# A store of pooled sums issued two half-steps later in SyncE's order (spectral and scan block, 4 images of 256 x 256 x 256, one core)

## The chip, the cores and the metric

The kernel runs on one core of one Trainium2 chip. The metric is the device time of one execution in microseconds (us), smaller being better. TensorE is PE, VectorE is DVE, ScalarE is ACT, GpSimd is POOL. SyncE (SP) computes nothing here: it waits on semaphores and issues transfers, in the order in which the program writes them.

## The reference

The input x is 4 images of 256 channels and 256 x 256 points in float32. Two layers follow each other. Cut to what matters:

```python
# layer 0
xp  = einsum('bchw,mc->bmhw', x, w_in)               # 256 -> 16 channels
fs  = fft2(xp); enh = fs * gain                      # gain from angle and radius
x   = x + einsum('bmhw,cm->bchw', ifft2(enh).real, w_out)
# layer 1
y = group_normalise(x)                               # mean and variance of one image
y = mean over 2x2 points of y                        # 128 x 128 points are left
y, gate = split(einsum('oc,bchw->bohw', w_in1, y))
y = silu(depthwise_conv3x3(y))
rows, cols = scans of y along rows and along columns, both ways
y = 0.5 * (rows + cols) * sigmoid(gate)
out = x + resize_bilinear(einsum('oc,bchw->bohw', w_out1, y))
```

The pooled sums that this case is about are the sums over 2 x 2 points of the input x. They are formed while x passes through the chip the first time, kept in device memory (`pool_d`), and read back twice in the scan layer of their image.

## The kernel before, in words

**Stages.** The four images go through a list of stages that all engines follow: A (the first pass over x of image 0), B (the Fourier part of image 0), then for each image b a stage D (convolution, gates and scans of image b) and a stage E (the output of image b). Stage D of image b also makes the first pass over image b+1, and stage E of image b also holds the Fourier part of image b+1. So the first pass, which the change touches, runs alone in A and beside the scans in D of images 0, 1 and 2; D of the last image has none. At the end of a stage all engines meet (`phase`).

**The first pass.** An image is 64 halves `a`, two for each of 32 pairs `p` (16 rows of the image, first 128 and then the other 128 channels). A half is a 1 MB load into one of six slots of `ring` (line 383). DVE adds its rows (line 1018) and then its columns (line 1027, which counts up `pool_done`) into `pooled[p % 2]`, two buffers, so the columns of the even half of pair p+2 first wait until the store of pair p has landed (`pool_out0` or `pool_out1`). ACT squares each half (line 737). PE projects a pair once both halves are there (line 561) and ACT stores the projection. A slot is free again when DVE, ACT and, for the pair, PE are done with it; SP then loads the half six places later.

**SyncE's order.** `half_step(b, a)` is SP's share of half a. At an even half it calls `load_upto`, which issues the load of half a+4 once its slot is free. At an odd half it first waits for `pool_done` of that same half, issues the 0.5 MB store of the pair's pooled sums (line 403), and then calls `load_upto` for half a+4. In stage A, `load_basis` and two very small moves (`move_rowb`, `fetch_rowb`) stand among the half-steps.

**Stage D** has 71 steps. In the row part (steps 0 to 31) SP's order in each step is: load the pooled sums of image b that `low` will use (line 470, behind `low_ps`, which PE counts up), every fourth step a load from `ps_d` (line 476), the store of a row scan's sums (`store_sum`, line 480, which waits for the merge of seven steps back, line 1236 on DVE), and then the half-steps of the next image, one for each step. In the column part (steps 36 to 67) there are no sum stores, and 32 halves are spread over the 36 steps from 32 on. Row scan 30 is stored in step 37, row scan 31 in step 38. PE's share of a step is the gates' matmuls (661, 664), the convolution's (680), `low` (643, 645) and at an odd half the projection (561).

**The turn from rows to columns.** The gate's tanh (line 870 on ACT) begins in step 36. It writes the buffers `rst` from which the row sums are stored, so its first two instances wait until every even, or every odd, row sum has landed:

```python
if j < 2:
    act.wait_ge(s[f"sum_out{q}"], 256 * (b + 1))
```

All that ACT does afterwards, the gates of the column scans (837 to 840), the squares and the projection's copy among it, stands behind that wait in ACT's order.

Of the kernel before, what the change touches and what calls it, by code (L numbers as in the profile page):

```python
# [133 lines left out]
SLOTS = 6  # L134
# [45 lines left out]
def build(nc, B, x, out, t):  # L180
    ctx = ExitStack()
    with ctx:
# [3 lines left out]
        def scratch(name, shape, dt=F32):  # L186
            return nc.dram_tensor(name, shape, dt, kind="Internal").ap()
# [3 lines left out]
        pool_d = scratch("pool_d", [B, 32, P, 1024])  # L191
# [63 lines left out]
        def zv(a, n):  # L255
            return Z[:, a:a + n]
        vert = [zv(q * 1024, 1024) for q in range(2)]
        pooled = [zv(2048 + q * 1024, 1024).rearrange("p (h n) -> p h n", h=2) for q in range(2)]
# [48 lines left out]
        s = {n: ctx.enter_context(nc.semaphore(n)) for n in names.split()}  # L307

        order = stages(B)
        uses, use_of = [], {}  # L310
# [36 lines left out]
        def _(sp):  # L347
# [21 lines left out]
            def load_upto(u):  # L369

                while nxt[0] <= min(u, len(uses) - 1):
                    n, q = nxt[0], nxt[0] % SLOTS
                    if n >= SLOTS:
                        kind, b, i = uses[n - SLOTS]
                        if kind == "A":
                            sp.wait_ge(s["pool_done"], 64 * b + i + 1)
                            sp.wait_ge(s["square_done"], 64 * b + i + 1)
                            sp.wait_ge(s["proj_ps"], 32 * b + i // 2 + 1)
                        else:
                            sp.wait_ge(s[f"x_out{q}"], 16 * stored[n - SLOTS])  # L380
                    kind, b, i = uses[n]
                    p, h = divmod(i, 2)
                    sp.dma_start(ring[:, q, :], x[b, h * P:(h + 1) * P, p * 2048:(p + 1) * 2048]).then_inc(s[f"x_in{q}"], 16)
                    nxt[0] += 1
# [6 lines left out]
            def fetch_rowb():  # L391
                sp.wait_ge(s["rowb_out"], 16)
                sp.dma_start(yv(1024, P * CM)[0:1, :].rearrange("o (m l) -> o m l", l=P), rowb_d.rearrange("(o l) m -> o m l", o=1),
                             allow_slow_non_contiguous=True).then_inc(s["rowb_in"], 16)

            def half_step(b, a):

                p, e = divmod(a, 2)
                if e == 0:
                    load_upto(use_of["A", b, a] + SLOTS - 2)  # L400
                else:
                    sp.wait_ge(s["pool_done"], 64 * b + a + 1)
                    sp.dma_start(pool_d[b, p], pooled[p % 2].rearrange("p h n -> p (h n)")).then_inc(s[f"pool_out{p % 2}"], 16)
                    load_upto(use_of["A", b, a] + SLOTS - 2)

            def load_image(b, c):
                if c >= 4:
# [35 lines left out]
            for k, (kind, b, other) in enumerate(order):  # L443
                if kind == "A":
                    for a in range(64):
                        half_step(b, a)
                        if a % 2 and 2 <= a // 2 + 2 < GCHUNKS:
                            load_basis(a // 2 + 2)
                        if a == 2 * GCHUNKS + 5:
                            move_rowb()  # L450
                        if a == 2 * GCHUNKS + 13:
                            fetch_rowb()
                    for q in range(2):
                        sp.wait_ge(s[f"pool_out{q}"], 256 * (b + 1))
# [8 lines left out]
                if kind == "D":  # L463
# [22 lines left out]
                    for step in range(STEPS):  # L486
                        j = step + 1 if step + 1 < 32 else step - 3 if step + 1 >= ROWSTEPS else None
                        if j is not None and 2 <= j < 64:
                            load_pooled(j)
                            if j % 4 == 3 and 8 <= j + 1 < 64:  # L490
                                load_stack((j + 1) // 4)
                        if 0 <= step - 7 < 32:
                            store_sum(step - 7)
                        if other is not None:
                            for a in halves_in_layer(step):
                                half_step(other, a)
# [852 lines left out]
```

## Time and profile before

| | |
|---|---|
| median of 3 runs | 4376.05 us (4375.13 to 4378.26) |
| the profiled execution | 4369.08 us, its span 4367.3 us |
| PE / DVE / ACT / POOL busy | 85% / 76% / 40% / 9% of the span |
| issued by SP in `ring`, each 1024 KB | 512 transfers |
| stores of pooled sums, each 512 KB | 128 |

The span runs from the first to the last instruction; the profiled execution's own time is 1.8 us longer. Shares of busy time are averages over stages with different limits, so the stages have to be read one by one. The memory side moved 299 GB/s over the span.

### The profile page before, as it was taken

The page shows a single profiled execution, that of the slowest core. Times are in us where ns is not written, and L with a number is a line of the kernel's source. Part 1 is how long each engine was busy: PE and PEld are TensorE (multiplying, and loading weights), DVE is VectorE, ACT ScalarE, POOL GpSimd, SP SyncE. Part 2 cuts the span into 40 slices and gives each one's busy share as a digit, 9 for nine tenths or more (in the row PEclk, how much of TensorE's full clock was granted, in tenths as well). Part 3 has the DMA queues.
Part 4 walks back from the last instruction along what each step waited for, and adds up shares of the span by engine and source line. Part 5 has one row for each costly group of instructions (what it writes and reads, how often), then busy time and mean ns, then how long its engine had stood idle before and what let it go on. Part 6 is the DMA issues. An engine that isn't in the chain of part 4 may idle for free.

```text
span 4367.3 us, 39835 instructions
## 1 busy us (share of the span) xinstructions
PE 3701.0 (85%) x12644; PEld 1590.4 (36%) x12644; DVE 3340.4 (76%) x4760; ACT 1745.5 (40%) x2430; POOL 404.6 (9%) x428
## 2 busy tenths in 40 slices
PE   4448599887899979986899879988799879997888
PEld 1116333322454323322455323322355424432322
DVE  3445489897887769987788759989688757898776
ACT  4543177784111047686111027778111005573000
POOL 0000000002111100001112100000212100002231
PEclk7559899998999989998999989999899989999999
DMA  9991488798999988798899998889899993356999
GB/s 342 328 323 50 144 280 279 278 358 298 329 334 339 370 302 280 268 343 313 313 336 341 349 340 281 272 316 352 298 335 334 335 344 107 120 188 247 407 411 403
DMA packets 322877, 1308.84 MB, mean 300 GB/s; under 512 B 43254, under 2 KB 45046, under 8 KB 224366
## 3 DMA queue, kind: packets, MB, share of 16 engines
q1 hardware_dynamic: 190574, 870.02, 56.5%
q10 hardware_dynamic: 132096, 436.28, 26.4%
q8 instruction: 104, 1.70, 0.2%
q14 instruction: 103, 0.84, 0.1%
HBM read 840.57 MB, written 465.58 MB: 299 GB/s over the span
## 4 chain that ended last, share of the span: by engine, by line
PE 55%; DMA 17%; ACT 9%; DVE 9%; issue 6%; ACTq 2%; SPq 2%; POOL 1%; DVEq 0%; POOLq 0%
PE bank L709 14%; PE bank L680 10%; PE bank L643 6%; PE bank L712 4%; DMA ring<-in_x 4%; DMA Z<-gate_d 4%; PE bank L661 3%; PE bank L664 3%; PE bank L561 2%; PE bank L593 2%; DMA Y<-proj_d 2%; PE bank L601 2%; PE bank L574 2%; PE bank L583 2%; ACT Z L737 2%
## 5 line engine op out<-in xcount | busy, mean ns | idle before, releaser
L709 PE MATMUL bank<-Z,wup 128*128 128x512 f32 x2048 | 971.9, 615 | 197.3 <-DVE Z L1278 101.4
L1298 DVE TENSOR_TENSOR ring<-ring,bank 128x1024 f32<-128x1024 f32 x512 | 601.7, 1216 | 282.1 <-PE bank L712 255.5
L643 PE MATMUL bank<-Z,wpool 128*128 128x512 f32 x1024 | 515.2, 628 | 167.7 <-DMA Z<-ps_d 85.3
L709 PEld LDWEIGHTS bank<-Z,wup 128*128 128x128 f32 x2048 | 386.3, 194 | 683.0 <-issue 514.1
L737 ACT ACTIVATE Z<-ring 128x2048 bf16<-128x2048 f32 x256 | 487.5, 1904 | 145.6 <-DMA ring<-in_x 54.9
L680 PE MATMUL bank<-Y,taps 128*128 128x512 f32 x1040 | 473.4, 597 | 4.3 <-ACT Y L854 4.3
L939 POOL TENSOR_TENSOR Y<-Y,Z 128x512 f32<-128x512 f32 x128 | 169.2, 1322 | 3140.8 <-DMA Z<-gate_d 3140.8
L1018 DVE TENSOR_TENSOR Z<-ring 128x1024 f32<-128x1024 f32 x256 | 312.6, 1221 | 167.8 <-DMA ring<-in_x 159.2
L561 PE MATMUL bank<-ring,wproj 128*32 128x512 f32 x2048 | 303.2, 711 | 86.1 <-DMA ring<-in_x 65.3
L643 PEld LDWEIGHTS bank<-Z,wpool 128*128 128x128 f32 x1024 | 197.7, 198 | 473.7 <-issue 361.2
L661 PE MATMUL bank<-Y,wscan 128*128 128x512 f32 x512 | 309.0, 686 | 18.3 <-ACT Y L851 18.3
L1220 DVE TENSOR_TENSOR_SCAN Z<-Z 128x516 f32<-128x516 f32 x256 | 312.5, 1221 | 0.0
L1213 DVE TENSOR_TENSOR_SCAN Z<-Z 128x516 f32<-128x516 f32 x256 | 310.1, 1211 | 0.0
L664 PE MATMUL bank<-Y,wscan 128*128 128x512 f32 x512 | 299.7, 667 | 1.2 <-DVE Z L1208 1.1
L712 PE MATMUL bank<-Z,wxe 32*128 32x512 f32 x2048 | 298.7, 653 | 0.0
L1201 DVE SCALAR_TENSOR_TENSOR Z<-Y,vec,Z 128x512 f32<-128x512 f32 x384 | 288.0, 750 | 2.8
L680 PEld LDWEIGHTS bank<-Y,taps 128*128 128x128 f32 x1040 | 189.7, 188 | 273.9 <-issue 265.5
L1208 DVE SCALAR_TENSOR_TENSOR Z<-bank,vec,Z 128x512 f32<-128x512 f32 x256 | 191.0, 746 | 76.1 <-ACT Z L840 76.1
L837 ACT ACTIVATE Z<-bank,vec 128x512 f32<-128x512 f32 x256 | 174.9, 683 | 150.3 <-PE bank L661 79.5
L1201 DVE SCALAR_TENSOR_TENSOR Z<-Y,vec,bank 128x512 f32<-128x512 f32 x128 | 94.8, 741 | 178.6 <-PE bank L680 178.6
L854 ACT ACTIVATE Y<-bank,stat 128x512 f32<-128x512 f32 x128 | 99.6, 778 | 302.7 <-PE bank L645 302.7
L839 ACT ACTIVATE Z<-Z,cols 128x512 f32<-128x512 f32 x256 | 184.8, 722 | 8.3
(163 smaller groups left out, 4282.1 us busy)
## 6 DMA issues: line engine op xcount, KB each, us to landing
ring<-in_x SPq DMA_DIRECT2D x512, 1024.0 KB, 8.2
out<-ring ACTq DMA_DIRECT2D x256, 1024.0 KB, 8.9
Z<-pool_d SPq DMA_DIRECT2D x256, 512.0 KB, 5.1
pool_d<-Z SPq DMA_DIRECT2D x128, 512.0 KB, 3.9
proj_d<-Z ACTq DMA_DIRECT2D x128, 256.0 KB, 5.3
sum_d<-Z SPq DMA_DIRECT2D x128, 256.0 KB, 4.4
gate_d<-Z ACTq DMA_DIRECT2D x128, 256.0 KB, 6.0
Z<-sum_d ACTq DMA_DIRECT2D x128, 256.0 KB, 5.8
```

The costliest lines, as they stand in the source:

```text
L561: last = mm(bank[32 * k:32 * k + 32, 7, :], wproj[:, h, :], src[:, k * 512:(k + 1) * 512], start=h == 0, stop=h == 1)
L643: mm(dst, wpool[:, h, o * P:(o + 1) * P], pl[j % 2][:, h, :], start=h == 0, stop=False)
L661: mm(bank[:, 2 + q, :], wscan[:, 2 * col, :], rhs, start=True, stop=True).then_inc(s["z_ps"], 1)
L664: mm(bank[:, 4 + q, :], wscan[:, 2 * col + 1, :], rhs, start=True, stop=True).then_inc(s["v_ps"], 1)
L680: last = mm(bank[:, i % 2, :], taps[:, n, :], rhs, start=n == 0, stop=n == len(TE_TAPS) - 1, skip_group_check=i >= 2)
L709: mm(bank[:, 2 * pair[e] + m, :], wup[:, h * P:(h + 1) * P], up[p % 2][:, a:a + 512], start=True, stop=False)
L712: last = mm(bank[:, 2 * pair[r // 2] + r % 2, :], wxe[g32, p % 2, h * P:(h + 1) * P], xe_c[p // 2 % 2][g32, :], start=False, stop=True)
L737: A(junk, src, ACT.Square, accum_out=sum_xx[b % 2][:, a:a + 1]).then_inc(s["square_done"], 1)
L1018: tt(vr, xr[:, :, 0, :], xr[:, :, 1, :], ALU.add).then_inc(s["ve_pool"], 1)
L1201: stt(rows4(conv[i % 2]), src, dw[:, tap:tap + 1], rows4(acc), ALU.mult, ALU.add).then_inc(s["ve_conv"], 1)
L1220: v.tensor_tensor_scan(out=fsc[q][:, 0:SCAN], data0=keep[q][:, 0:SCAN], data1=take[q][:, 0:SCAN], initial=0.0, op0=ALU.mult, op1=ALU.add)
L1298: tt(xv, xv, bank[:, 2 * pair:2 * pair + 2, :].rearrange("p k n -> p (k n)"), ALU.add).then_inc(s["added"], 1)
```

## The change

The store becomes a function of its own. `half_step` always issues its load first; at the odd half of pair p it then stores pair p-1, whose sums were finished two halves earlier. The last odd half stores its own pair too. The bytes moved, the number of transfers and all work on the other engines stay as they are.

```diff
+            def store_pooled(b, p):
+                sp.wait_ge(s["pool_done"], 64 * b + 2 * p + 2)
+                sp.dma_start(pool_d[b, p], pooled[p % 2].rearrange("p h n -> p (h n)")).then_inc(s[f"pool_out{p % 2}"], 16)
+
             def half_step(b, a):
 
                 p, e = divmod(a, 2)
-                if e == 0:
-                    load_upto(use_of["A", b, a] + SLOTS - 2)
-                else:
-                    sp.wait_ge(s["pool_done"], 64 * b + a + 1)
-                    sp.dma_start(pool_d[b, p], pooled[p % 2].rearrange("p h n -> p (h n)")).then_inc(s[f"pool_out{p % 2}"], 16)
-                    load_upto(use_of["A", b, a] + SLOTS - 2)
+                load_upto(use_of["A", b, a] + SLOTS - 2)
+                if e == 1 and p:
+                    store_pooled(b, p - 1)
+                if a == 63:
+                    store_pooled(b, p)
```

## Rows read from the trace of the kernel before

**Rows 1.** Stretches: from:to, length, busy of PE, PEld, DVE, ACT, POOL, clock, DMA share, GB/s

```profile
0.00:270.00 270.00, 126.42 (x1288) 40.99 (x1292) 107.84 (x195) 132.23 (x156) 0.20 (x4) 0.63 1.01 333
560.00:800.00 240.00, 240.00 (x738) 95.07 (x737) 225.96 (x314) 178.34 (x247) 0.00 (x0) 1.00 0.82 278
850.00:1030.00 180.00, 152.00 (x457) 49.58 (x456) 163.28 (x198) 157.85 (x215) 0.00 (x0) 0.95 0.95 351
```

**Rows 2.** Waits of SP's queue over the whole span: total us, times, longest

```profile
SPq L403 <- DVE Z L1027: 629.8, 123, 18.5
```

**Rows 3.** SP's order of time around an odd half, row part of stage D

```profile
607.81 0.32 SPq L470 DMA_DIRECT2D Z<-pool_d  x1
608.17 0.43 SPq L480 DMA_DIRECT2D sum_d<-Z  x1
610.39 0.32 SPq L403 DMA_DIRECT2D pool_d<-Z  x1
610.82 0.37 SPq L383 DMA_DIRECT2D ring<-in_x  x1
```

**Rows 4.** DVE's order of time behind it (start, length, idle before)

```profile
617.55 0.70 DVE L1027 SCALAR_TENSOR_TENSOR Z<-Z 128x512 f32<-128x512 f32 x1
...
622.26 0.75 DVE L1201 SCALAR_TENSOR_TENSOR Z<-Y,vec,bank 128x512 f32<-128x512 f32 x1 [0.46 <-PE bank L680]
```

**Rows 5.** Issues in 610.7:611: size, us from issue to landing

```profile
ring<-in_x SPq DMA_DIRECT2D x1, 1024.0 KB, 7.5
pool_d<-Z SPq DMA_DIRECT2D x1, 512.0 KB, 3.4
```

**Rows 6.** Issue at 791.00, right behind a store issued at 790.57

```profile
ring<-in_x SPq DMA_DIRECT2D x1, 1024.0 KB, 5.8
```

**Rows 7.** SP's order of time at the turn from rows to columns

```profile
814.86 0.32 SPq L403 DMA_DIRECT2D pool_d<-Z  x1
...
815.70 0.78 SPq L470 DMA_DIRECT2D Z<-pool_d  x1
...
821.58 0.32 SPq L480 DMA_DIRECT2D sum_d<-Z  x1
826.36 0.32 SPq L403 DMA_DIRECT2D pool_d<-Z  x1
826.79 0.37 SPq L383 DMA_DIRECT2D ring<-in_x  x1
827.20 0.75 SPq L470 DMA_DIRECT2D Z<-pool_d  x1
827.99 0.46 SPq L480 DMA_DIRECT2D sum_d<-Z  x1
```

**Rows 8.** PE's and DVE's order of time there

```profile
824.33 1.98 PE L643 MATMUL bank<-Z,wpool 128*128 128x512 f32 x4 [2.34 <-DMA Z<-pool_d]
...
826.25 0.69 DVE L1236 TENSOR_TENSOR Z<-Z 128x512 f32<-128x512 f32 x1
```

**Rows 9.** ACT's order of time there

```profile
837.30 0.78 ACT L870 ACTIVATE Z<-bank,stat 128x512 f32<-128x512 f32 x1 [9.44 <-DMA sum_d<-Z]
```

**Rows 10.** The sum stores issued at 827.99 and, in the last stage D, 3843.93

```profile
sum_d<-Z SPq DMA_DIRECT2D x1, 256.0 KB, 9.2
...
sum_d<-Z SPq DMA_DIRECT2D x1, 256.0 KB, 4.2
```

**Rows 11.** ACT's first line 870 in the second and the last stage D

```profile
1852.68 0.78 ACT L870 ACTIVATE Z<-bank,stat 128x512 f32<-128x512 f32 x1 [9.00 <-DMA sum_d<-Z]
...
3848.23 0.78 ACT L870 ACTIVATE Z<-bank,stat 128x512 f32<-128x512 f32 x1 [5.31 <-DMA sum_d<-Z]
```

**Rows 12.** Column part: SP's and DVE's order of time

```profile
893.40 0.32 SPq L470 DMA_DIRECT2D Z<-pool_d  x1
...
905.31 0.69 DVE L1027 SCALAR_TENSOR_TENSOR Z<-Z 128x512 f32<-128x512 f32 x1
```

**Rows 13.** The chain that ended last, where stage A gives way to B

```profile
301.13 9.04 DMA pool_d<-Z
```

## Prediction, on record before the changed kernel ran

> **What bounds the kernel now.** I read three views: the busy time by stretch, to learn which engine sets the pace where the first pass runs; SP's own waits, to learn whether the moved store holds anything up; and the order of time on SP, DVE, PE and ACT around it, with the landing of single transfers. The reader is to see three regimes [rows 1]. Stage A is bound by transfers: DMA share 1.01, PE busy 126 of 270 us. The row part of a stage D is bound by PE, busy 240 of 240 us, DVE 226. The column part has ACT (158) and DVE (163 of 180 us) nearly full and a DMA share of 0.95.
>
> SP's queue spends 629.8 us, 123 times, waiting for DVE's column sums before the store (line 403) [rows 2]. That is large, but SP is no bottleneck, and most of what stands behind this wait would wait for something else anyway. In a row step the next thing behind store and load is the load for `low`, which waits for PE. What has to be found is a place where the queue behind the store was late for an engine that sets the pace.
>
> **What the change moves.** For each odd half of a first pass (32 in A, 32 in each of three stages D) the wait on the same half's `pool_done` goes. In its place SP issues the 1 MB load of half a+4, whose slot was free long before, and then the 0.5 MB store of pair p-1, whose sums are done. Three SP positions follow: the load is earlier, everything of the next step is no longer behind DVE, and the store of a pair is about one pair later and behind one more load. The bytes and the number of issues are the same, so SP's own issue time (0.3 to 0.4 us each) is too.
>
> **Term 1, the turn from rows to columns: gain.** Here SP's wait reaches the critical engine. ACT's first line 870 stood idle 9.44 us until the last even row sum had landed, at 837.3 [rows 9]. Its data, the merge of row scan 30, was ready at 826.25 + 0.69 = 826.9 [rows 8]. SP was then held by the store of half 35 (issued 826.36), issued the 1 MB load (826.79) and the 0.5 MB load for `low` (827.20), and only then, at 827.99, the sum store, which took 9.2 us to land [rows 7, 10]. With no first pass beside it, in the last stage D, the same store took 4.2 us, and ACT's wait was 5.31 us [rows 10, 11]. So two parts can shrink: 1.1 us from data to issue, and 5.0 us of queue.
>
> After the change the load of half 39 and the store of pair 16 follow the sum store of 821.58 directly, at about 822. The load for `low` waits for PE's `low` of two scans back. That matmul waited 2.34 us for a transfer issued at 815.70, itself behind the store at 814.86 [rows 7, 8]; with that store's wait gone the transfer goes out some 6 us earlier, PE's 2.34 us disappear, `low` ends near 824.2 and the next load is issued near 824.3. The sum store goes out at 827.0. Ahead of it from 821.58 on are 0.25 + 1 + 0.5 + 0.5 MB, with itself 2.5 MB, or 2.62 million bytes. At 351 GB/s, the rate of the column part [rows 1], they need 7.5 us, to 829.1. A store and a load together (1.57 million bytes) landed 0.43 + 5.8 = 6.2 us after the store's issue [rows 6]; at the same rate 4.5 us of it are bytes, so 1.7 us are fixed: 830.8. The projection's 0.25 MB in between adds 0.7: 831.5. The floor is 827.0 + 4.2 = 831.2. I take 832.0, a gain of 5.3 us. The bounds are 827.0 + 9.2 = 836.2 (gain 1.1, if the queue is as full as before) and 831.2 (gain 6.1).
>
> Is it kept? The second of these waits, for scan 31, comes after a gate, a copy and a square on ACT, about 7 us of work, and its store is issued about 5.5 us after the first one with some 2 MB before it; it should be just in time. From there ACT sets the pace of the column part and everything follows it. The other two stages of this kind show the same: ACT idle 9.00 us in the second [rows 11], and much the same in the third. Three stages: 3 x 5.3 = 15.9 us.
>
> **Term 2, the row part: cost.** The even columns of pair p+2 on DVE wait for the store of pair p. Before, that store (610.39, landed 3.4 us later [rows 3, 5]) had a whole pair in hand. Now the store of pair p goes out after the next pair's load. At 608.17 SP issues the sum store; then come the load at 608.6 and the old pair's store at about 609.0. DVE wants the buffer at 617.55 and has 0.46 us to spare behind that, since it waits for PE at 622.26 [rows 4]; so the limit is 618.0. Ahead, issued from 607.81 on, are 0.5 + 0.25 + 1 + 0.5 MB, 2.25 MB in all. Before, the same four transfers in another order were complete at 610.82 + 7.5 = 618.3 [rows 3, 5]. If the two that move finish as much earlier as they are issued (1.8 us), the store lands at 616.5 and nobody waits. If the total is set by the DMA engines' throughput, it lands at 618.3, 0.3 us past the limit; where the projection's 0.25 MB stands between as well, at the 278 GB/s of this part [rows 1] 0.9 us more, though it may be counted in already. I take 0.6 past the limit for this end. Some 14 pairs in each of 3 stages make 42: 0.6 x 42 = 25 us at worst, as PE, which sets the pace, hangs on DVE's taps and takes. The DMA share of 0.82 in this part [rows 1] is nearer to the first case. I take 0.07 us a pair, 3 us.
>
> The Trainium skill, page "DMA: Bandwidth & Descriptors", section "Queues, rings and completion order", says that each DMA engine consumes one queue's descriptors in ring order and that the semaphore write lands only after every earlier write of that engine; by this the store cannot be seen as landed before the load ahead of it. The trace agrees so far: the store at 610.39 landed at 613.8, the load behind it at 618.3. The rule speaks against this change. By it alone the row part would cost between nothing and the 25 us above, as the load ends early or late.
>
> **Term 3, the column part: nothing.** SP issues the store after the load for `low` (893.40) and the ring load, near 894.2; DVE wants the buffer at 905.31 [rows 12]. Even with the 9.2 us of the crowded turn [rows 10] and 0.7 us for 0.25 MB more it lands at 904.1. Loads for `low` come earlier, but ACT sets the pace. If the cover fails by 1 us in each of 14 pairs of three stages, it costs 42 us; that end I leave to the slow rival.
>
> **Term 4, stage A: about nothing.** DVE now adds the even columns only after a store that stands behind two more loads, so DVE follows the transfers by one group more. DMA share 1.01 says that bytes set the time, and a full group (2.5 MB, over 6 us) is still queued when a store lands and DVE's 3 us of sums begin, so the queue doesn't run dry. At the end the last store (9.04 us from 301.13 to its landing [rows 13]) now has the last prefetch ahead of it instead of behind it: 1 MB, up to 3 us, against a load issued earlier during DVE's block of gain work. I take 0, bounds -3 and +5.
>
> **Sum.** -15.9 + 3 + 0 = -13 us. The profiled execution took 4369.08 us, its span 4367.3; it should become 4356. The median of the runs shown is 7 us above the profiled one, so I forecast a median of 4376 - 13 = 4363 us, -0.30%.
>
> **Rivals.**
> (a) The gain is hidden or handed back: the sum store moves only to the 1.1 us bound, or ACT waits again at the second scan (3 x 1.1 = 3.3 us gained), and the rows cost about 3: 4376. For it: the column part's DMA share of 0.95. Against it: ACT's 5.31 us in the stage without a first pass.
> (b) The store becomes DVE's wait in the row part. It decides when the pair's store lands later than 0.46 us past the time at which DVE wants the buffer; from 0.2 us past this limit (8 us) half of term 1 is gone, from 0.6 us it costs 25: -16 + 25 = +9, 4385. If the earlier loads also hurt term 1, it is up to 4394. For it: the old order's landing, past the limit. Against: the issue 1.8 us earlier and the idle part of the DMA engines.
> (c) The change only reorders: if all that stood behind the store also waited for PE, the time stays at 4376 within 2 us. The wait at 826.36 with the merge done at 826.9 speaks for a small share of it; the 5 us of queue against it.
>
> **Chances and range.** Forecast 50%, (a) 20%, (b) 22%, (c) 8%. About 0.2% (9 us) is what a measurement of this kernel can tell from no change. The forecast holds 4354 to 4367; I put all its 50% on faster. (a) and (c) are 28% same; (b) splits, 2% same and 20% slower. The range from 4355 to 4386 leaves out the best ends of the first and the worst of (b); the forecast's own is 4355 to 4369.
>
> **What would show it.** Right: ACT's first line 870 of the first stage D waits about 4 us for the sum instead of 9.44, and the column part begins 5 us sooner; SP's wait at the store is near nothing and its waits for PE and for slots grow; DVE's line 1027 waits for `pool_d` seldom; PE stays full in the rows, at the same matmuls for each us. Wrong: line 1027 idle for `pool_d` by tens of us, PE below full in 560:800, or a stage A longer by more than 5 us.

## The result: 0.5% faster, 1.6 to 2 times the forecast size

| | before | after |
|---|---|---|
| median, first comparison (5 runs each) | 4375.13 us | 4349.38 us (4338.92 to 4352.03) |
| ratio, with its 95% interval | 1 | 0.9946 (0.9928 to 0.9963) |
| span of the profiled execution | 4367.3 us | 4349.7 us |
| the changed kernel measured again | 4366.74 us | 4346.10 us, ratio 0.9947 (0.9935 to 0.9960) |

The medians differ by 25.8 us and, measured again, by 20.6; the two profiled spans by 17.6. A ratio is an estimate with its interval and can differ from the quotient of the two medians by up to 0.1%. The forecast was 13 us (0.30%), with a range from 4355 to 4386: the sign was right, the size was not, and the time lies below the range.

The stretches that answer to [rows 1], the column part moved by 10 us, since it begins earlier:

```profile
0.00:270.00 270.00, 131.12 (x1308) 43.89 (x1308) 113.25 (x199) 139.02 (x163) 0.20 (x4) 0.61 0.99 348
560.00:800.00 240.00, 240.00 (x735) 95.43 (x728) 226.96 (x314) 178.73 (x249) 0.00 (x0) 1.00 0.82 273
840.00:1020.00 180.00, 146.32 (x456) 46.36 (x454) 162.98 (x195) 156.65 (x212) 0.00 (x0) 0.98 0.97 349
```

The row part is as it was: PE full, DVE at 227. Stage A is not: 348 GB/s against 333, and more work done on PE, DVE and ACT. The difference shows in its first part, here from the trace of before and then of after:

```profile
50.00:100.00 50.00, 25.04 (x320) 9.75 (x320) 18.36 (x30) 24.51 (x32) 0.00 (x0) 0.64 1.01 343
```

```profile
50.00:100.00 50.00, 28.30 (x380) 11.55 (x384) 21.61 (x34) 27.06 (x33) 0.00 (x0) 0.62 1.02 385
```

The DMA share is 1.01 and 1.02, full both times, but the second moves 12% more bytes. SP's order of time there:

```profile
94.05 2.27 SPq L383 DMA_DIRECT2D ring<-in_x  x2
96.35 0.43 SPq L398 DMA_DIRECT2D pool_d<-Z  x1
96.86 0.43 SPq L363 DMA_DIRECT2D Y<-in_basis  x1
103.01 2.27 SPq L383 DMA_DIRECT2D ring<-in_x  x2
```

Two ring loads, the store, a gain basis. Before it was store, load, basis, load:

```profile
86.81 0.33 SPq L403 DMA_DIRECT2D pool_d<-Z  x1
87.24 0.59 SPq L383 DMA_DIRECT2D ring<-in_x  x1
87.87 0.44 SPq L363 DMA_DIRECT2D Y<-in_basis  x1
88.85 0.33 SPq L383 DMA_DIRECT2D ring<-in_x  x1
96.90 0.33 SPq L403 DMA_DIRECT2D pool_d<-Z  x1
```

From store to store it took 8.7 us on average between 45 and 155 us, against 9.9 before.

SP's and DVE's waits over the span, after (names as in [rows 2]; line 398 is the store now, and all later lines stand three lower):

```profile
SPq L473 <- PE bank L648: 1155.8, 240, 8.9
...
SPq L398 <- DVE Z L1030: 32.3, 25, 5.7
```

```profile
DVE Z L1030 <- DMA pool_d<-Z: 146.8, 42, 14.2
...
DVE Z L1021 <- DMA ring<-in_x: 10.5, 6, 3.6
```

SP's 629.8 us behind DVE are down to 32.3; its wait for PE's `low` rose from 937.7 to 1155.8. DVE's column sums now wait 146.8 us for the late store. Of these, 138.3 us lie in stage A. There DVE waited 159.2 us for ring loads before and waits 10.5 for them now, so most of its idleness has only changed its name.

The turn from rows to columns, which answers to [rows 7 to 9]: SP, DVE, ACT, and the landing of the sum store issued at 820.19.

```profile
815.23 0.37 SPq L383 DMA_DIRECT2D ring<-in_x  x1
815.64 0.74 SPq L398 DMA_DIRECT2D pool_d<-Z  x1
817.25 0.32 SPq L473 DMA_DIRECT2D Z<-pool_d  x1
820.19 0.32 SPq L483 DMA_DIRECT2D sum_d<-Z  x1
```

```profile
819.47 0.69 DVE L1239 TENSOR_TENSOR Z<-Z 128x512 f32<-128x512 f32 x1
```

```profile
826.07 0.78 ACT L873 ACTIVATE Z<-bank,stat 128x512 f32<-128x512 f32 x1 [4.99 <-DMA sum_d<-Z]
...
832.96 0.76 ACT L873 ACTIVATE Z<-bank,stat 128x512 f32<-128x512 f32 x1
```

```profile
sum_d<-Z SPq DMA_DIRECT2D x1, 256.0 KB, 5.8
```

The sum store goes out when its merge ends (0.03 us behind it, not 1.1) and lands in 5.8 us, not 9.2. ACT waits 4.99 us, not 9.44, and the second tanh 6.9 us later waits for nothing. The other two turns have 5.04 and 5.02 us.

The row part's store, the risk of the forecast:

```profile
618.31 0.36 SPq L383 DMA_DIRECT2D ring<-in_x  x1
618.72 0.49 SPq L398 DMA_DIRECT2D pool_d<-Z  x1
```

```profile
627.99 0.69 DVE L1030 SCALAR_TENSOR_TENSOR Z<-Z 128x512 f32<-128x512 f32 x1 [0.74 <-DMA pool_d<-Z]
```

That store landed in 9.2 us, and DVE waited 0.74 us. It is the worst of this row part: between 575 and 790 us the twelve stores of the regular pairs took 7.5 to 9.2 us and landed 0 to 1.0 us before DVE began, waits included. Over the first row part and its turn DVE waited 1.9 us for them in all; over the second and third 4.0 and 2.6, at most 1.22 us at once.

### Where the time went, stage by stage

In us, from the profiled execution of each kernel. "Half 39" is the start of DVE's row sums of that half, counted from 0. "First Fourier load" is the end of stage A, "rows" the 31 steps from DVE's first to its last first tap, "turn" from there to the first gate tanh, "columns" from it to the last.

| | half 39 | first Fourier load | rows (3 stages) | turn | columns |
|---|---|---|---|---|---|
| before | 192 | 310.3 | 253.8 each | 26.9, 26.5, 26.9 | 191.3, 191.5, 191.0 |
| after | 179 | 304.6 | 253.8 each | 22.5, 22.5, 22.5 | 190.9, 191.0, 191.0 |
| after, again | 181 | 304.5 | 253.8 each | 22.6, 22.7, 24.2 | 191.1, 191.1, 191.1 |

Stage A ends 5.8 us sooner (4.3 are left when B is over, 2.3 in the repeat), and the three turns give 12.8 us. These are 17 us, about the difference of the spans. Parts that no kernel here changes on purpose differ by as much between profiles: the start of a stage D to its first tap is 20.8 to 34.9 us, and an output stage with a Fourier part takes 502 to 514 us from its first Fourier load to the next stage D. Runs of the kernel before lay between 4358.48 and 4384.84 us, so the 3 to 9 us between these 17 and the medians can't be given to a place.

### The profile page after: what moved, and what is told of

It reads as the page before. It is cut to its first block, busy times and chain, and to the rows that moved or that the text cites. A ratio compares the mean times of both kernels' runs of the same rounds, so it can differ in the third digit from the quotient of the medians.

```text
span 4349.7 us, 39835 instructions
## 1 busy us (share of the span) xinstructions
PE 3685.7 (85%) x12644; PEld 1584.0 (36%) x12644; DVE 3336.1 (77%) x4760; ACT 1744.7 (40%) x2430; POOL 402.1 (9%) x428
## 4 chain that ended last, share of the span: by engine, by line
PE 56%; DMA 18%; DVE 9%; ACT 8%; issue 5%; ACTq 1%; SPq 1%; POOL 1%; DVEq 0%; POOLq 0%
PE bank L712 15%; PE bank L683 10%; PE bank L646 6%; DMA pool_d<-Z 5%; PE bank L715 5%; DMA Z<-gate_d 4%; PE bank L664 3%; PE bank L667 3%; PE bank L596 2%; DMA Y<-proj_d 2%; PE bank L604 2%; DMA gate_d<-Z 2%; PE bank L577 2%; PE bank L586 2%; PE bank L564 2%
## 5 line engine op out<-in xcount | busy, mean ns | idle before, releaser
L646 PE MATMUL bank<-Z,wpool 128*128 128x512 f32 x1024 | 495.4, 607 | 108.1 <-DMA Z<-ps_d 84.4
L1021 DVE TENSOR_TENSOR Z<-ring 128x1024 f32<-128x1024 f32 x256 | 312.0, 1219 | 21.3 <-DMA ring<-in_x 10.5
L1030 DVE SCALAR_TENSOR_TENSOR Z<-Z 128x512 f32<-128x512 f32 x256 | 176.4, 689 | 154.3 <-DMA pool_d<-Z 146.8
```

The costliest lines, as they stand in the source:

```text
L646: mm(dst, wpool[:, h, o * P:(o + 1) * P], pl[j % 2][:, h, :], start=h == 0, stop=False)
L1021: tt(vr, xr[:, :, 0, :], xr[:, :, 1, :], ALU.add).then_inc(s["ve_pool"], 1)
```

## The experiments

All ratios are against the kernel before on the same chip, with 95% intervals.

**The first image's pass alone.**

```diff
+                if b:
+                    if e == 1:
+                        store_pooled(b, p)
+                    load_upto(...)
+                else:
+                    ... the new order
```

> The new order in the first pass of image 0 (stage A) alone; the three first passes inside the scan stages keep the order of before. The trace of the changed kernel has stage A and B end 4.3 us earlier and the first Fourier load go out 5.8 us earlier. Theory S (the stage gains add up): 4 to 7 us faster than before, the turn waits of ACT's tanh stay at 9.0 to 9.4 us. Theory N (the 25.7 us between the medians are mostly not in the store's order but in the luck of the output stages): this kernel lies anywhere within 10 us of before, with no clear order in its stage A.

Measured: 4363.88 us against 4370.00, ratio 0.9986 (0.9971 to 1.0001). Half 39 at 180 us, first Fourier load at 305.6, turns 26.5 to 26.8 us. Stage A's gain is there alone in the profile, and the 6 us of the medians agree, though the interval just touches 1.

**The scan stages alone** (the same edit with `if b == 0`).

> The new order in the three scan stages alone, stage A as before. Theory S: the turn waits fall from 9.0-9.4 to about 5.0 us, 13 us in all, and with the earlier ends of these stages the time is 13 to 20 us lower than before; this and the stage A kernel together give the whole change. Theory N: the stage times fall by 13 us and the total by an amount that doesn't follow from them.

Measured: 4363.13 us against 4370.00, ratio 0.9982 (0.9968 to 0.9996); span 4354.8. Turns 22.2, 22.5 and 22.4 us, ACT waiting 4.74 to 5.00; stage A as before (310.0). The turns and the span (12.5 us shorter) are near what Theory S said; the 6.9 us between the medians are less than its 13 to 20. By stage the gains add up; by medians the two parts make 13 us, less than the 20.6 to 25.8 of both.

**Load first, store in the same half.**

```diff
                 load_upto(...)
-                if e == 1 and p:
-                    store_pooled(b, p - 1)
+                if e == 1:
+                    store_pooled(b, p)
```

> In all four first passes the ring load is issued first at the odd half, but then the store of the same pair, still behind the wait for DVE's column sums: only the load moves, what follows the store does not. Theory Q (what counts is what stands behind the store's wait in SP's order: the load for the low matmul, the sum store, the gain bases): nearly nothing is gained, turn waits stay within 1 us of 9.4, total within 5 us of before. Theory L (the earlier 1 MB loads are the gain): most of the 25 us comes.

Measured: 4343.15 us against 4370.00, ratio 0.9931 (0.9913 to 0.9949). Half 39 at 177 us, first Fourier load at 303.7, turns 22.9, 23.1 and 22.9 us, ACT waiting 5.42 to 5.62. Theory Q fell. All of the gain comes without any delay of the store: it is enough that the load no longer stands behind the wait. At the turn the load goes out 5.2 us ahead of the sum store, where it was 1.2 before, and the sum store has landed 6.0 us after its issue:

```profile
816.66 0.45 SPq L383 DMA_DIRECT2D ring<-in_x  x1
821.02 0.32 SPq L398 DMA_DIRECT2D pool_d<-Z  x1
821.38 0.43 SPq L471 DMA_DIRECT2D Z<-pool_d  x1
821.86 0.75 SPq L481 DMA_DIRECT2D sum_d<-Z  x1
```

**The store late, the wait kept**, the other half of the change.

```diff
+                if e == 1:
+                    sp.wait_ge(s["pool_done"], 64 * b + a + 1)
                 load_upto(...)
                 if e == 1 and p:
                     store_pooled(b, p - 1)
```

> The other half of the change alone: SP still waits at the odd half for that half's column sums, then issues the load, then the store of the pair before. Only the store moves. Theory L (the load's earlier issue is the gain, the store's delay is neutral or a small loss): within 4 us of before or up to 8 us slower, turn waits 8.5 to 10 us, half 39 of stage A pooled at 191 us or later. Theory D (the delay of the store out of the crowded place is a gain of its own): 5 us or more faster, turn waits below 8 us.

Measured: 4462.63 us against 4366.74, ratio 1.0213 (1.0195 to 1.0230). Neither theory had its size: 96 us slower. First Fourier load at 358.1 (+48 us), columns 201.0, 202.4 and 196.6 (+5 to +11 each), the turn's wait 7.5 to 7.6 us. In stage A:

```profile
DVE Z L1032 <- DMA pool_d<-Z: 188.7, 29, 9.8
```

```profile
50.00:100.00 50.00, 25.27 (x320) 9.76 (x320) 18.81 (x30) 23.36 (x29) 0.00 (x0) 0.50 0.99 329
```

DVE waits for the store; SP waits for DVE (210.1 us over stage A, before the ring loads); and the next store stands behind both: a loop. In the row part alone this kernel stays at 253.8 us.

**The store three half-steps late, in the scan stages.**

```diff
+                if e == 0 and p >= 2:
+                    store_pooled(b, p - 2)
```

> In the three scan stages the store of a pair goes out three half-steps after its sums instead of two, behind the load of the next even half; stage A as in the changed kernel. It is the term of the prediction that was put at 3 us, enlarged: the buffer is wanted by DVE in the same step. If the store's lateness can set the pace of the row part, line 1027 now waits for it at nearly every pair, 4 to 8 us each, the 253.8 us of the row part become 300 or more and the kernel is 100 us or more slower. If DVE's slack hides it, the row part stays at 253.8 us.

Measured: 4669.25 us, ratio 1.0694 (1.0669 to 1.0719). The three row parts take 350.7, 343.6 and 351.2 us, the columns 5 more each, and DVE waits in the rows like this:

```profile
609.21 0.69 DVE L1037 SCALAR_TENSOR_TENSOR Z<-Z 128x512 f32<-128x512 f32 x1 [7.58 <-DMA pool_d<-Z]
```

One half-step later, the store of two buffers sets the pace. The changed kernel stands just ahead of this cliff.

**Only the two pairs at the turn.**

```diff
+                late = b > 0 and p in (16, 17)
+                if e == 1 and not late:
+                    store_pooled(b, p)
                 load_upto(...)
+                if e == 1 and b > 0 and p in (17, 18):
+                    store_pooled(b, p - 1)
```

> The new order for pairs 16 and 17 of the three scan stages alone, which stand at the turn from rows to columns; all else in the order of before. If term 1 of the prediction stands by itself, the turn waits fall from 9.0-9.4 to about 5.0 us, the turn stretches from 26.9 to 22.5 us, and the kernel is about 12 us faster, with stage A (first Fourier load at 310 us) and the ends of the stages as before. If the column part gives it back, the turn is shorter and the columns longer.

Measured: 4361.63 us against 4369.19, ratio 0.9978 (0.9964 to 0.9992), 7.6 us where about 12 were expected; the three turns are 11.6 us shorter. Turns 23.0, 22.8 and 22.9 us, ACT waiting 5.35 to 5.46, columns 191.4, 191.7 and 191.0, first Fourier load at 312.0. Term 1 stands by itself in the stages, with six pairs of 128 moved.

**What sets stage A's pace: four runs.** First the basis ahead of the odd half's wait, in the kernel before:

```diff
-                        half_step(b, a)
                         if a % 2 and 2 <= a // 2 + 2 < GCHUNKS:
                             load_basis(a // 2 + 2)
+                        half_step(b, a)
```

> The kernel of before, but in stage A the load of a gain basis stands ahead of the odd half's wait for DVE instead of behind it. Theory P (stage A was paced by a latency loop: basis load behind DVE's wait, about 14 us to land, gain matmuls, projection, release of ring slots; not by bytes): half 39 is pooled some 10 us earlier than the 192 us of before, as in the changed kernel (179), and 3 to 7 us of it are left at the end of stage A. Theory R (the ring loads' own earlier issue does it): stage A like before within 2 us.

```profile
50.00:100.00 50.00, 27.42 (x368) 10.30 (x368) 18.73 (x32) 24.39 (x30) 0.00 (x0) 0.57 1.02 358
```

```profile
88.44 0.33 SPq L403 DMA_DIRECT2D pool_d<-Z  x1
88.88 1.17 SPq L383 DMA_DIRECT2D ring<-in_x  x2
90.11 0.49 SPq L363 DMA_DIRECT2D Y<-in_basis  x1
98.61 0.33 SPq L403 DMA_DIRECT2D pool_d<-Z  x1
```

Measured: 4372.38 us against 4370.00, ratio 1.0003 (0.9987 to 1.0019); half 39 at 193 us, 358 GB/s from 50 to 100 us. Theory P fell. This order deserves a second look: the two ring loads now stand side by side, with basis and store behind them, and nothing is gained. What differs from the changed kernel is that the basis goes out before the store and not behind it, and that the odd load still stands behind the wait for DVE.

Then DVE's columns at once, also in the kernel before:

```diff
                         pool_rows(b, a)
-                        if a:
-                            pool_cols(b, a - 1)
+                        pool_cols(b, a)
```

> The kernel of before, but in stage A DVE adds the columns of a half right behind its rows, not behind the next half's rows. SP's wait at the odd half then ends one half's landing earlier. Theory O (stage A's pace was a loop: next half lands, columns, store, odd load issued, 13 us to land): half 39 is pooled at 182 us or earlier instead of 192, a pair takes 8.5 us instead of 9.7, and the end of stage A is 4 us or more earlier, with SP's order untouched. Theory M (the mix of transfers in SP's order sets the rate): half 39 stays at 190 us or later.

Measured: 4369.27 us against 4369.19, ratio 0.9996 (0.9982 to 1.0011); half 39 at 193 us, 344 GB/s. Theory O fell too: the wait ended sooner and nothing followed. Then the wait away and the queue's old order kept:

```diff
+                if e == 1 and p:
+                    store_pooled(b, p - 1)
                 load_upto(...)
-                if e == 1 and p:
-                    store_pooled(b, p - 1)
```

> The store of the pair before, whose sums are done, goes out ahead of the odd half's load in all four first passes: no wait for DVE is left at this place, but the transfers stand in the queue in the order of before (store, load, basis, load). Theory W (the wait is what cost): stage A's first part runs at the 385 GB/s of the changed kernel against 343, half 39 is pooled at 176 to 182 us, turn waits are about 5 us, and the kernel is as fast as the changed one or as load first, 20 to 27 us below before. Theory M (the order in the queue sets the rate): 345 GB/s and half 39 at 190 us or later.

```profile
50.00:100.00 50.00, 24.74 (x320) 9.73 (x320) 18.26 (x31) 23.71 (x31) 0.00 (x0) 0.64 1.02 332
```

```profile
90.98 0.33 SPq L383 DMA_DIRECT2D ring<-in_x  x1
91.46 0.33 SPq L398 DMA_DIRECT2D pool_d<-Z  x1
91.90 0.36 SPq L383 DMA_DIRECT2D ring<-in_x  x1
96.51 0.35 SPq L363 DMA_DIRECT2D Y<-in_basis  x1
101.20 0.33 SPq L383 DMA_DIRECT2D ring<-in_x  x1
```

Measured: 4355.30 us against 4369.94, ratio 0.9967 (0.9955 to 0.9979). 332 GB/s, half 39 at 197 us, first Fourier load at 318.2, 8 us later than before. The turns are 21.5, 22.5 and 21.5 us. So the two gains part here: in the scan stages the removed wait is enough, and in stage A it is worth nothing in this order. SP does not run free there either: of the 100 us from 50 to 150 it waits 42.7 for the projection at the ring loads and 40.8 for the gain matmuls at the basis. Last, the changed kernel with the basis between its two loads:

```diff
+                        if a % 2 and 2 <= a // 2 + 2 < GCHUNKS:
+                            load_basis(a // 2 + 2)
                         half_step(b, a)
```

> The changed kernel with the gain basis issued between the even and the odd half's load of stage A, not behind the store. Theory W: stage A's first part stays at 385 GB/s, half 39 at 182 us or earlier. Theory M: a basis between two ring loads slows the queue, 345 to 360 GB/s, half 39 at 188 us or later.

```profile
50.00:100.00 50.00, 25.38 (x322) 9.81 (x323) 18.82 (x30) 24.39 (x30) 0.00 (x0) 0.57 1.02 342
```

Measured: 4365.07 us against 4369.94, ratio 0.9986 (0.9970 to 1.0001); half 39 at 200 us, first Fourier load at 323.4. Theory W fell: with no wait for the sums of a pair just pooled, a changed order alone brings the rate from 385 down to 342 and 332 GB/s, even below what Theory M gave. But Theory M in its plain form, that the order alone sets the rate, does not hold either: the basis ahead of the wait left the ring loads side by side at 358, and the kernel with the store late and the wait kept has the changed kernel's own order at 329. The kernels with stage A as before lay at 343 to 353, the changed kernel's two profiles and the new order in the first image alone at 385 to 388. A loop through a late store is not excluded in this last kernel: its store lands after 16.8 us, DVE waits 58.9 of 100 us for it, and SP 77.3 for DVE.

**A version that beats the changed kernel.** Load first, as above, and the gates' tanh writes other buffers:

```diff
-                            if j < 2:
-                                act.wait_ge(s[f"sum_out{q}"], 256 * (b + 1))
-                            else:
+                            if j >= 2:
                                 act.wait_ge(s[f"gate_out{q}"], 16 * (n // 2))
-                            A(rst[q], bank[:, q, :], ACT.Tanh, ...)
+                            A(conv[q], bank[:, q, :], ACT.Tanh, ...)
```

The next activation and the store of the gate take `conv[q]` too.

> A version to beat both: load first and the store in the same half (4343 us), and the gates' tanh writes the two convolution buffers, free by then, instead of the buffers from which the row sums are stored, so its first two instances wait for no store. If the turn waits (5.4, 5.6, 5.5, 5.1 and 1.8 us) are on the path that ends last, 15 to 23 us less than load first alone, about 4325 us; if PE or DVE are then late, under 8 us less.

Measured: 4331.52 us against 4366.74, ratio 0.9917 (0.9899 to 0.9934). No tanh waits for a sum store; the turns are 17.4 us each and 12.9 in the last stage D (17.4 in the changed kernel). Beside load first alone (ratio 0.9931) it is some 6 us by ratios and 12 by medians, with intervals that overlap: less than the 15 to 23 us expected. The turns alone give 5.5 us three times and 4.3 once, of which the last stage's column part gives back 2.6; the rest of the difference can't be given to a place. The same kernel again, as the measure of the next:

> Load first with the gates' own buffers again, on this chip, as the measure for the kernel with the small moves on ACT's queue: 33 to 36 us faster than before.

Measured: 4332.41 us against 4369.19, ratio 0.9911 (0.9891 to 0.9930). Beside it, the two moves of 4-byte elements on ACT's queue:

```diff
-                        if a == 2 * GCHUNKS + 5:
-                            move_rowb()
...
+                        if a == 2 * GCHUNKS + 1:
+                            act.wait_ge(s["gain_t"], GCHUNKS)
+                            act.dma_start(rowb_d, ...)
```

> On top of load first and gates apart: the two moves of 4-byte elements in stage A go out on ACT's queue instead of SP's. If SP's 14 and 10 us at the loads behind them cost stage A its lead (half 39 pooled 14 us earlier, half 63 only 7), stage A ends another 5 to 12 us earlier. If the DMA engines themselves are held, nothing changes, or ACT's squares are late instead.

Measured: 4332.93 us, ratio 0.9908 (0.9890 to 0.9926), no different; first Fourier load at 305.2, against 301.7. SP's long issues are gone, but ACT's next issue behind each move now takes 15.89 and 15.70 us. So the kernel is as fast with the moves on either queue, and whether they cost stage A its lead stays open.

The changed kernel's repeat, whose numbers stand in the tables above, had this ahead of it:

> The changed kernel again, beside the others on one chip, as their measure. 12 to 26 us faster than before: first-image kernel (6) and scan-stage kernel (7 by runs, 12.5 by its span) add up to the lower end, the first comparison gave 26.

## Why the prediction was right in sign and wrong in size

**Term 1, the turn: right, a little large.** Forecast 5.3 us for each of three stages, 15.9 in all; measured 4.4, 4.0 and 4.4 in the profiles, 12.8. The issue went to the end of the merge as said. The store's flight was put at 5.0 us (827.0 to 832.0) and took 5.8. ACT was to wait 4.1 us and waited 5.0. That the gain is kept, because the second tanh comes just in time and ACT sets the pace from there, held: the columns are as long as before.

**Term 2, the row part: right mechanism, no cost.** Forecast 3 us, bound 25; measured 253.8 us in every row part, to the tenth. DVE waited 0.74 us for the store in the pair shown and at most 1.22 in any pair of that profile's rows, and its idle time behind PE, some 0.46 us a pair, takes in most of it. The transfer's landing of 7.5 to 9.6 us over the three stages is where the sum had put it: 616.5 to 618.3 from an issue at 609.0 is 7.5 to 9.3. The Trainium skill, page "DMA: Bandwidth & Descriptors", section "Queues, rings and completion order", says that the semaphore write lands only after every earlier write of that DMA engine. The trace agrees: the load of 618.31 landed after 8.4 us, at 626.7, the store of 618.72 after 9.2, at 627.9, and none of the 124 stores issued next behind a ring load landed before it.

**Term 3, the column part: right.** 190.9 to 191.0 us against 191.0 to 191.5.

**Term 4, stage A: the step that failed.** "DMA share 1.01 says that bytes set the time" was the reason for a zero with bounds of -3 and +5. The bytes didn't set it. With the same kinds of transfers and the same share, 385 GB/s were moved instead of 343, half 39 came 13 us sooner, and 5.8 us of that were left at the end of the stage. What set it is shown in part. It is not the wait alone: without it, but in the order of before, the rate was 332 GB/s and the first Fourier load went out at 318.2 us; and hastening the basis or DVE's sums left half 39 at 193. It is not the order alone: with the two ring loads side by side, but the odd one behind the wait, they went at 358 GB/s, and with the changed kernel's very order and the wait kept in front of the odd load they went at 329. Both together, the new order and an odd load ahead of that wait, gave 384 to 398 each time, with the store late or not. Nor was the odd load's slot long free here, as the forecast had it for every stage: from 50 to 150 us SP waited 45.5 us, 11 times, for the projection before ring loads. Why the same transfers go slower in the other kernels stays open: no run here changed the basis itself, or the order with SP's issue times held. The profile of before would have allowed a doubt: 405 to 423 GB/s from 170 to 200 us, where the bases are over, at a share of 1.00 to 1.02.

**The sum.** -12.8 - 4.3 = -17.1 us is what the stages show, against -13 forecast; the spans differ by 17.6. The medians say 20.6 and 25.8. The term that was missing is 4 to 6 us; term 1 was 3 too large and term 2's 3 us were not there. The other 3 to 9 us stand in no stage; scatter from run to run is the likely reason, but not a shown one. The range ended at 4355, where the best bounds of terms 1 and 4 end together. Stage A went 1 to 3 us beyond its bound, which is less than the 6 us by which the median missed the range.

**The rivals.** (a), the gain handed back, and (c), order only, are refuted by the turn. (b), the store as DVE's wait, didn't happen here but is real, and near: one half-step more costs 7%. Nor had the forecast seen that the change is two edits of opposite sign. With the wait still ahead of the load the store's delay costs 2.1%; the load's move without the delay gives about what both give (0.9931 against 0.9947, with intervals that overlap).

## What to carry to other kernels

When an issue queue stands behind a wait, ask which of the things behind it were ready: here the 1 MB load, whose slot is free earlier, and moving it alone is the whole gain. Once it is moved, delaying the store adds nothing that the runs show, only a risk. A DMA share of 1.0 is not proof that bytes set the time; compare the GB/s of stretches with the same share, and look at what stands between the large transfers. Where a store is given slack, count how far it is from the next use of its buffer: here 0 to 1 us was left.

## What the runs showed of the hardware

The same mix of transfers on one queue (2 MB of loads of 8 KB a partition, a 0.5 MB store, a 480 KB basis, with the projection's 0.25 MB from ACT) went at 384 to 398 GB/s from 50 to 100 us in the kernels with the order load, load, store, basis and no wait ahead of the second load, and at 332 to 358 in other orders, each at a DMA share of 1.01 to 1.02. The first order with the wait kept ahead of the second load went at 329, at a share of 0.99. Behind moves of 8 KB in 4-byte elements the next issues of the same queue were long: in the changed kernel 13.97 us for two ring loads behind the first move, 10.47 behind the second; with the moves on ACT's queue 15.89 and 15.70 us for ACT's next issue. Behind the first move, between 190 and 200 us, the DMA engines moved 39 GB/s at a share of 1.06.
